# Four of the score-bank fills of a batch's last head pair move from ScalarE to VectorE

### Which function is being tuned?

```python
def _attention(x, W_qkv, W_out, b_out):
    qkv = x @ W_qkv
    q, k, v = jnp.split(qkv, 3, axis=-1)
    # 16 heads of 64
    attn = jnp.einsum('bqhd,bkhd->bhqk', q, k) * DH ** (-0.5)
    attn = jax.nn.softmax(attn, axis=-1)
    out = jnp.einsum('bhqk,bkhd->bqhd', attn, v).reshape(Bq, Tq, INNER)
    return out @ W_out + b_out
...
x = x + g_msa * _attention(_modulate(_layernorm(x), sh_msa, sc_msa), W_qkv, W_out, b_out)
x = x + g_mlp * _ff(_modulate(_layernorm(x), sh_mlp, sc_mlp), W1, b1, W2, b2)
# then the second block on x
```

### Which lines change?

In the last pair of each batch, VectorE instead of ScalarE copies the fills of steps 7, 9, 11 and 15; step 13 and the even steps stay on ScalarE. VectorE counts its fills on a semaphore of its own, and whoever waits for fills looks at the right one of the two, or at both. A fill n on VectorE stands in its program behind all that VectorE does in the double step d with 2d + 3 = n: fill 7 behind d = 2, fill 9 behind the additions 6 and 7, fill 11 behind addition 9, fill 15 behind the additions 12 and 13. It still waits for the exponential of step n-2.

```diff
+VECTOR_FILLS = (7, 9, 11, 15)
...
+def fills(S):
+    g, s = divmod(S, STEPS)
+    mine = sum(1 for n in VECTOR_FILLS if g % PAIRS == PAIRS - 1 and n <= s)
+    by_vector = g // PAIRS * len(VECTOR_FILLS) + mine
+    return g % PAIRS == PAIRS - 1 and s in VECTOR_FILLS, S + 1 - by_vector, by_vector
...
+        def wait_fill(eng, S):
+            by_vector, scalar_count, vector_count = fills(S)
+            if by_vector:
+                eng.wait_ge(vfill_done, vector_count)
+            else:
+                eng.wait_ge(fill_done, scalar_count)
...
 # VectorE
+                def last_fill(s):
+                    S = ((b + 1) * PAIRS - 1) * STEPS + s
+                    dve.wait_ge(neg_ld, 16 * (S // TT + 1))
+                    dve.wait_ge(exp_done, S - 2 + 1 + EXP_CREDIT)
+                    v.tensor_copy(st[S % 2], mb[:, S // TT % NC, :, :]).then_inc(vfill_done, 1)
...
                                 add_last(p, 14)
                                 add_last(p, 15)
+                            if 2 * d + 3 in VECTOR_FILLS:
+                                last_fill(2 * d + 3)
                             continue
...
 # ScalarE
-                        if d < 7 or not last:
+                        if not last or (2 * d + 3 < STEPS and 2 * d + 3 not in VECTOR_FILLS):
                             fill(S + 1)
...
 # TensorE, scores of step S
-                pe.wait_ge(fill_done, S + 1)
+                wait_fill(pe, S)
```

More of the change, by code:

```diff
@@ L367, in dit_kernel @@
         st_full, exp_done, pv_done, presum_done = sem("st_full"), sem("exp_done"), sem("pv_done"), sem("presum_done")
-        fill_done, last_done = sem("fill_done"), sem("last_done")
+        fill_done, vfill_done, last_done = sem("fill_done"), sem("vfill_done"), sem("last_done")
         o_free, norm_done = sem("o_free"), sem("norm_done")
@@ L393, in wait_addition, with wait_fills @@
                 eng.wait_ge(presum_done, count + PRESUM_CREDIT)
+        def wait_fill(eng, S):
[4 more added lines that the diff above has]
+                eng.wait_ge(fill_done, scalar_count)
+        def wait_fills(eng, S):
+            _, scalar_count, vector_count = fills(S)
+            eng.wait_ge(fill_done, scalar_count)
+            if vector_count > 0:
+                eng.wait_ge(vfill_done, vector_count)
         x_v = x.rearrange("b (p t) d -> b p t d", p=P)
@@ L459, in negative_maxima @@
                 if m > 1:
-                    sp.wait_ge(fill_done, (m - 1) * TT)
+                    wait_fills(sp, (m - 1) * TT - 1)
                 if p == 0 and b > 0:
@@ L649, in pair @@
                         if last and s == 10:
-                            pool.wait_ge(fill_done, g * STEPS + TT)
+                            wait_fills(pool, g * STEPS + TT - 1)
                             attention_lead(b, PAIRS - 2, slice(0, T))
@@ L654, in pair @@
                         if last and s == 13:
-                            pool.wait_ge(fill_done, (b + 1) * PAIRS * STEPS)
+                            wait_fills(pool, (b + 1) * PAIRS * STEPS - 1)
                             attention_lead(b, PAIRS - 1, slice(0, CH))
```

### What did one profiled run look like?

How to read it: one execution, slowest core, us unless ns; L and a number is a source line. 1 busy time by engine, 2 the same in 40 slices (tenths; PEclk the granted TensorE clock), 3 DMA queues, 4 the chain that set the end, 5 groups by cost and what they waited for, 6 DMA issues and landing times.

```text
span 1092.6 us, 17477 instructions
## 1 busy us (share of the span) xinstructions
PE 1052.0 (96%) x6572; PEld 683.5 (63%) x6572; DVE 728.0 (67%) x1163; ACT 731.5 (67%) x864; POOL 665.6 (61%) x367
## 2 busy tenths in 40 slices
PE   8899999999999998999999999999999999889997
PEld 6665555565556553888886555555565555358986
DVE  5656566666656576976896557565666567587677
ACT  3267777777777788383256778777777778855434
POOL 2079797878888997100004878987878797910000
PEclk9999999999999999999999999999999999999999
DMA  5111111011001001301003111001000010020101
GB/s 169 40 30 33 57 30 30 20 34 55 21 30 30 30 21 58 88 1 49 20 1 107 30 68 30 30 21 30 30 30 20 31 32 28 20 81 7 40 1 39
DMA packets 29951, 41.52 MB, mean 38 GB/s; under 512 B 4102, under 2 KB 22956, under 8 KB 29868
## 3 DMA queue, kind: packets, MB, share of 16 engines
q1 hardware_dynamic: 29836, 40.39, 11.6%
q10 hardware_dynamic: 32, 0.01, 0.0%
HBM read 38.16 MB, written 2.23 MB: 37 GB/s over the span
## 4 chain that ended last, share of the span: by engine, by line
PE 78%; DVE 7%; ACT 6%; issue 4%; POOL 3%; DMA 1%; SPq 0%; ACTq 0%; DVEq 0%; POOLq 0%
PE ps L1427 17%; PE ps L1467 16%; PE ps L1446 13%; PE ps L1480 9%; PE ps L1399 7%; PE ps L1407 5%; PE ps L1592 4%; ACT pb L1254 3%; PE ps L1456 2%; POOL acc L689 2%; PE ps L1633 2%; ACT ps L1215 1%; DVE mpart L833 1%; DVE acc L974 1%; PE ps L1378 1%
## 5 line engine op out<-in xcount | busy, mean ns | idle before, releaser
L689 POOL TENSOR_TENSOR acc<-acc,pb 128x1024 f32<-128x1024 f32 x176 | 420.1, 2387 | 65.7 <-ACT pb L1254 49.5
L833 DVE TENSOR_REDUCE mpart<-ps 128x1 f32<-128x512 f32 x512 | 327.9, 683 | 196.1 <-PE ps L1427 194.9
L1254 ACT ACTIVATE pb<-ps 128x1024 f32<-128x1024 f32 x256 | 261.8, 1023 | 138.1 <-PE ps L1446 136.5
L1215 ACT COPY ps<-mb 128x1024 f32<-128x1024 f32 x256 | 260.3, 1017 | 29.4 <-DVE mpart L833 5.4
L1467 PE MATMUL ps<-pb,vn 128*64 128x512 f32 x1024 | 247.5, 605 | 3.2 <-ACT o_raw L1228 3.2
L1427 PE MATMUL ps<-pt 64*128 64x512 f32 x1536 | 234.4, 409 | 12.5 <-DVE pt L820 8.7
L1427 PEld LDWEIGHTS ps<-pt 64*128 64x128 f32 x1536 | 135.7, 185 | 130.9 <-issue 83.1
L1446 PE MATMUL ps<-pt 64*128 64x512 f32 x1536 | 202.4, 393 | 7.5 <-ACT ps L1215 7.5
L1446 PEld LDWEIGHTS ps<-pt 64*128 64x128 f32 x1536 | 144.8, 185 | 51.4 <-ACT ps L1215 19.7
L544 POOL TENSOR_TENSOR rstd<-veps,nhalf 128x4 f32<-128x4 f32 x16 | 17.2, 1075 | 207.6 <-DVE veps L764 207.6
L1467 PEld LDWEIGHTS ps<-pb,vn 128*64 128x64 f32 x1024 | 62.7, 136 | 117.2 <-issue 77.1
(11 more groups left out here) (172 smaller groups left out, 1565.9 us busy)
## 6 DMA issues: line engine op xcount, KB each, us to landing
mb<-negative_rows SPq DMA_DIRECT2D x32, 512.0 KB, 3.8
wraw<-in_L_cond_W_qkv_dram SPq DMA_DIRECT2D x32, 128.0 KB, 2.4
wvraw<-in_L_cond_W_qkv_dram SPq DMA_DIRECT2D x16, 128.0 KB, 4.0
negative_rows<-negT SPq DMA_DIRECT2D x128, 1.0 KB
Wof<-in_L_cond_W_out_dram SPq DMA_DIRECT2D x2, 1024.0 KB, 5.4
W1s<-in_L_cond_W_dram SPq DMA_DIRECT2D x2, 1024.0 KB, 5.0
W2s<-in_L_cond_W_dram SPq DMA_DIRECT2D x2, 1024.0 KB, 7.8
xs<-in_x_dram SPq DMA_DIRECT2D x4, 256.0 KB, 4.9
```

What stands on the lines that cost most here:

```text
L689: g_.tensor_tensor(acc[:, c, :, :], other, pb[:, s % 4, :, :], ALU.add).then_inc(presum_done, 1)
L833: v.tensor_reduce(mpart[:, h * TPC + t, kc:kc + 1], ring[bank], AX.X, ALU.max).then_inc(ring_free[bank], 1)
L1215: a.copy(st[S % 2], mb[:, S // TT % NC, :, :]).then_inc(fill_done, 1)
L1254: a.activation(pb[:, s % 4, :, :], st[s % 2], ACT.Exp, scale=DH ** -0.5).then_inc(exp_done, 1)
```

### What were the times without the change?

| | |
|---|---|
| time, median of 3 runs | 1095.15 us |
| profiled execution, its own time | 1094.63 us |
| span in its trace | 1092.6 us |
| TensorE busy | 1052.0 us, 96% |
| ScalarE busy | 731.5 us, 67% |
| VectorE busy | 728.0 us, 67% |
| GpSimd busy | 665.6 us, 61% |
| chain that ended last | TensorE 78%, VectorE 7%, ScalarE 6% |
| fills L1215, ScalarE, x256 | 1017 ns each |
| maxima L833, VectorE, 128x512 from PSUM, x512 | 683 ns each |
| granted TensorE clock | 0.997 of full speed |

### Did it help?

Slower: a run takes 1.6% more time than it did.

The changed kernel took 1113.29 us (median of 4 runs, 1112.65 to 1115.05) against 1095.91 us for the kernel before (median of 4 runs): 17.4 us more, a ratio of 1.0161 with a 95% interval of 1.0145 to 1.0177. The forecast was 1106 us with a range up to 1111 us.

The account below looks back on a forecast made before the run. The last pair was taken as bound by TensorE's program order between the fill-scores-exponential chain and VectorE's additions. Batch 1's 4.7 us and batch 0's about 6 us make 10.7 us on 1095.15: about 1106 us, 8 in 10 between 1102 and 1111.

Parts of the forecast that it names:

- The end of the pair: Behind fill 15 in batch 1: scores, exponential and values of step 15 follow alone, 3 us, before the output product.
- Batch 0's wait ahead of the first fill: Last pair of batch 0: statistics stand ahead of fill 7, so scores 7 and the reciprocal wait too; batch 0 about 6 us.
- Main cause, forecast: Last pair: fill 9 waits behind additions 6 and 7, row sums 4.4 us late; batch 1's output product 4.7 us late.
- relieving ScalarE brings nothing: Last pair: taking four fills of 1.02 us from ScalarE gains nothing, since fill 9 there was no limit.
- one way to a gain: Second half of the last pair held by ScalarE's alternation: 8 us less, about 1087 us; chance of faster by over 0.2%: 0.04.
- The place of fill 15 in batch 1: Behind reciprocal, additions 10 to 13 and normalisation in VectorE's program, fill 15 ends near 974.5 instead of 968.3.

Follow-up runs that it names:

- TensorE kept busy: The changed kernel plus matmuls that nobody reads, into an idle bank, where TensorE otherwise waits for VectorE; 1108.62 us, ratio 1.0125 to the kernel before.

### Why was the prediction wrong?

The kernel was forecast slower and for the right reason, but the size was short: 10.7 us forecast, 17.4 us measured, 1113.29 us against a range of 1102 to 1111 us. Two steps failed. The end of the pair was put at 3 us and took 4.5 us at the full clock, and TensorE's clock had no term at all and cost 4 to 5 us. Batch 0's wait ahead of the first fill was short by about 1.5 us besides. Below, "the stage" is the last pair of a batch; it grew by 10.8 us in batch 0 and 8.7 us in batch 1.

**Main cause, forecast: VectorE executes its program in order, and two of the four fills stand behind long work in it.** A fill copies the row maxima into a score bank, and TensorE can't start the scores of a step before it. Fill 9 stands behind the additions 6 and 7 and fill 15 behind the reciprocal, the additions 10 to 13 and the normalisation. TensorE, also in program order, stops before scores 9 (6.67 us in batch 1) and before scores 15. With fill 9 alone on VectorE the kernel took 11.6 us more than before, with fill 15 alone 13.8 us more, with the other two alone 4.3 us more; with all four moved ahead of the additions the loss shrank to 10.5 us, and with the same program and no fill on VectorE it was gone (1095.01 us against 1095.02). In the profiled executions with fill 9 alone and with fill 15 alone, 2.4 us of the loss are a small slowed operation in batch 0 and not the fill; the last paragraph of this section has it. The Trainium skill, "TensorE: Matmul & The Clock Gate", section "Architectural detail: the array is 16× 32×32, not 1× 128×128", says that ScalarE and VectorE take their queues strictly first in, first out; the trace agrees, as fill 9 began at 967.24 us, when addition 7 ended, though the exponential of step 7, which it has to wait for, had ended 5.8 us earlier, at 961.49 us.

**That relieving ScalarE brings nothing: right.** The forecast had named one way to a gain: if ScalarE's alternation of exponentials and fills held the second half of the pair, the eight fills of 1.02 us would show in full, about 1087 us. ScalarE did alternate without a pause there in the kernel before (961.11 to 970.38 us in batch 1), but of the moved fills only fill 15 lies in that stretch, and TensorE had waited 0.39 us for it. For fill 9 it had waited 0.83 us and then 1.75 us for the additions anyway, and for fills 7 and 11 not at all. In the changed kernel ScalarE stood idle 21.6 us longer before its exponentials.

**The term for the end of the pair was mis-sized.** I had put scores, exponential and values of step 15 behind fill 15, 3 us. TensorE's program holds the values of steps 12 to 15 behind scores 15, 3.65 us at the full clock. The kernel before already showed the whole term: fill 15 ended at 968.29 us and the output product began at 972.82 us, 4.5 us later. In the changed kernel it was 4.5 us in batch 0 and, with the clock down, 6.2 us in batch 1 (984.59 to 990.82 us); with TensorE kept busy at the full clock it was 4.5 us in batch 1 too. So 1.5 us of the miss in each batch are the order, and 1.7 us in batch 1 alone are the clock. The place of fill 15 in batch 1 came out 0.8 us later than forecast, but that is partly luck: with TensorE kept busy it came 5.7 us late against 6.2 us forecast, and the clock, which was not in the sum, added 1.4 us.

**TensorE's clock was not in the sum.** The granted clock of the kernel before is 1.00 throughout this stage, and I took the durations from there. Behind the new waits it fell to between 0.50 and 0.84 in stretches of 5 us (from 420 to 440 us and from 965 to 990 us, where it was back at 1.00 from 975 to 985 us), which is time at 1.2 GHz mixed with time at 2.4 GHz, and six score matmuls took 1.65 us instead of 0.96. With matmuls that nobody reads put into the waits, the clock stayed at 1.00 and 4 to 5 us of the loss went away (13.7 us above before instead of 17.4; the two stages 80.1 us instead of 85.0). This is the largest missed term; the end of the pair makes 3.0 us in both batches together. The Trainium skill, "TensorE: Matmul & The Clock Gate", section "What's actually happening", calls the lower clock the default state, which activity lifts; the trace agrees, with a granted clock of 0.57 from 965 to 970 us, at the end of a wait of 6.67 us.

**Batch 0 was also short by the wait of the statistics.** I gave batch 0 about 6 us, and its stage grew by 10.8: 1.8 us of the difference are the clock and 1.5 us the end of the pair, and the last 1.5 us I put down to this wait, which had no figure of its own in the sum. Fill 7 stood behind the statistics, which waited for the load of the next batch's rows until 419.30 us, and scores 7 waited 4.36 us. In the kernel before the statistics ended 10.0 us after the start of the stage; in the three traces in which fill 7 stood behind them it started at 12.2 to 12.4 us. In each of these a small operation of VectorE had stood beside an addition of GpSimd: in the changed kernel a product with minus one, 128x8, which took 2.37 us instead of 0.17 and held the load back, in the other two the last operation of the statistics, 128x4, with 2.33 and 1.77 us. None of them is a moved fill; why they met GpSimd's addition in one execution and missed it in another stays open.

### What carries over to other kernels?

Before an operation is moved to an engine with a lower busy share, look up what stands ahead of it in that engine's program at that moment, and when the consumer needs it: the busy share (67% for both engines here) says nothing about either. Where TensorE goes in order, a late small operation also delays everything that stands behind it, here the values and the row sums, so count all of it up to the next place where the chains meet. And price a new wait of TensorE at more than its length: if the clock falls, the matmuls behind it take longer, here up to 1.9 times as long (the values 6 and 7 of batch 0 took 3.68 us instead of 1.94).

### What did the runs show of the hardware?

- The clock does not answer to the length of a wait alone. After 1.75 us of wait for the additions in the kernel before it stayed at 1.00; with fill 15 alone on VectorE, after 1.76 us at the same place of batch 1, which no moved fill of that batch precedes, twelve score matmuls took 2.73 us instead of 1.66. In the changed kernel, scores 15 took 0.96 us after 1.66 us of wait in batch 1, and the values right behind took 5.35 us; in batch 0 the same wait (1.67 us) was followed by values of 3.65 us. With fills 7 and 11 alone on VectorE the times of seven runs went with the mean granted clock, 1097.5 to 1098.9 us at 1.000 and 1102.0 to 1102.9 us at 0.994 or 0.995.
- A fill by VectorE, one input from SBUF and the output in PSUM, took 1.22 us also while GpSimd's subtraction (966.32 to 969.53 us) was under way. VectorE's operations with two SBUF inputs were slowed beside GpSimd: the normalisation took 2.67 us instead of 0.69, and additions 2.7 to 3.4 us instead of 1.22. The Trainium skill, "SBUF — State Buffer", section "SBUF: two separate sides", describes a port pair that a VectorE operation with two SBUF inputs and a GpSimd operation lock against each other for a whole instruction; the traces agree with both sides of it, the slowed operations and the fill that wasn't. So a fill itself was not slowed by GpSimd, and its cost was its place in the program; but GpSimd lengthens what stands ahead of it. With fill 15 alone on VectorE, additions 10 and 11 took 5.10 us in batch 0 and 2.56 us in batch 1, and scores 15 waited 5.87 and 3.09 us.
- A small operation with one SBUF input and its output in SBUF was slowed too: the product with minus one in batch 0, 128x8, took 0.17 us in the four traces in which it started 0.03 to 0.04 us ahead of GpSimd's addition, and 2.35 to 2.38 us in the four in which the addition started with it or up to 0.03 us ahead.
